# Loading each head pair's K and V in eight 512-row pieces instead of one

## What was changed

The load of K and the load of V of each head pair become eight loads each, of 512 key rows. Each piece has a key of its own, waits for the stores of its own rows alone (one `ksp`, four `vsp`), and a matmul reads the key of the piece that holds its key block. The number of bytes is the same.

```diff
         for w in range(C2):
             wsl = w % 2
-            kkw = kT_w[wsl].k()
-            kvw = v_w[wsl].k()
-            b.op("sync", lambda E, _w=w, _s=wsl: E.dma_start(
-                out=kT_w[_s].view(), in_=ksp_d[_w, :, :]),
-                reads=[f"ksp{g}" for g in range(0, S, 512)],
-                writes=[kkw], dma=True)
-            b.op("sync", lambda E, _w=w, _s=wsl: E.dma_start(
-                out=v_w[_s].view().rearrange("p (r c) -> p r c", r=RC),
-                in_=vsp_d[:, :, _w * 128:(_w + 1) * 128].rearrange(
-                    "r p c -> p r c")),
-                reads=[f"vsp{rc}" for rc in range(RC)],
-                writes=[kvw], dma=True)
+            kkw_keys = {}
+            kvw_keys = {}
+            for g in range(0, S, 512):
+                kk = kT_w[wsl].k(f"g{g}")
+                kkw_keys[g] = kk
+                b.op("sync", lambda E, _w=w, _s=wsl, _g=g: E.dma_start(
+                    out=kT_w[_s].ap(_g, _g + 512), in_=ksp_d[_w, :, _g:_g + 512]),
+                    reads=[f"ksp{g}"], writes=[kk], dma=True)
+                kv = v_w[wsl].k(f"g{g}")
+                kvw_keys[g] = kv
+                b.op("sync", lambda E, _w=w, _s=wsl, _g=g: E.dma_start(
+                    out=v_w[_s].ap(_g, _g + 512).rearrange(
+                        "p (r c) -> p r c", r=4),
+                    in_=vsp_d[_g // 128:_g // 128 + 4, :,
+                              _w * 128:(_w + 1) * 128].rearrange(
+                        "r p c -> p r c")),
+                    reads=[f"vsp{rc}" for rc in range(g // 128,
+                                                      g // 128 + 4)],
+                    writes=[kv], dma=True)
...
-                             reads=[kkw, kqT],
+                             reads=[kkw_keys[(kb // 4) * 512], kqT],
...
-                               _kvw=kvw):
+                               _kvw=kvw_keys[(kb // 4) * 512]):
```

## What the kernel has to compute

```python
xn = layernorm(x)
q, k, v = xn @ Wq.T + bq, xn @ Wk.T + bk, xn @ Wv.T + bv   # 16 heads of 64
q, k = rope(rmsnorm(q)), rope(rmsnorm(k))
scores = einsum('bqhd,bkhd->bhqk', q, k)
pattern = square(scores / 64) * causal          # no softmax
z = einsum('bhqk,bkhd->bqhd', pattern, v)
s = xn + z @ Wo.T
g = silu(top-2-of-8 mixture of experts on xn)
out = x + s * g
```

## Where the time went without the edit

| | before |
|---|---|
| measured time, median of 2 runs | 2440.47 us (2431.09 to 2449.85) |
| profiled execution, its own time | 2434.41 us |
| span of its slowest core (core 1) | 2432.8 us |
| busy TensorE / VectorE / ScalarE / GpSimd | 70% / 44% / 31% / 19% of the span |
| TensorE busy from 640 to 690 us | 46.15 of 50 us, granted clock 1.00 |
| TensorE busy from 690 to 740 us | 12.62 of 50 us, granted clock 0.60 |
| TensorE busy from 800 to 1500 us | 574.09 of 700 us, granted clock 0.62 |

### Its profile

How to read it: one execution, slowest core, us unless ns; L and a number is a source line. 1 busy time by engine, 2 the same in 40 slices (tenths; PEclk the granted TensorE clock), 3 DMA queues, 4 the chain that set the end, 5 groups by cost and what they waited for, 6 DMA issues and landing times.

```text
span 2432.8 us, 25339 instructions; the slowest of 8 cores (2409.8 to 2432.8 us)
## 1 busy us (share of the span) xinstructions
PE 1704.5 (70%) x6768; PEld 585.8 (24%) x6768; DVE 1072.6 (44%) x1636; ACT 764.7 (31%) x914; POOL 471.1 (19%) x322
## 2 busy tenths in 40 slices
PE   0103777887848888888778787887288688688785
PEld 0001333333321111112121211123133233233232
DVE  1103666656635455554545455531453343333332
ACT  0002444554434555555555655531000000000000
POOL 0000444553541111111111111110000300201103
PEclk9656898898975655655676757669589899898897
DMA  9996233223351011010101010026124534533532
GB/s 186 113 120 110 87 96 113 74 83 113 104 136 42 25 28 46 11 45 9 44 9 48 5 48 9 18 84 224 52 71 137 173 105 132 170 113 130 162 124 104
DMA packets 145106, 213.07 MB, mean 88 GB/s; under 512 B 57288, under 2 KB 86984, under 8 KB 143440
## 3 DMA queue, kind: packets, MB, share of 16 engines
q1 hardware_dynamic: 139104, 186.26, 24.3%
q0 software_dynamic: 5872, 25.20, 8.4%
HBM read 186.30 MB, written 67.11 MB: 104 GB/s over the span
## 4 chain that ended last, share of the span: by engine, by line
PE 34%; DMA 23%; DVE 14%; issue 8%; POOL 7%; ACT 6%; SPq 3%; another core or an unknown queue 3%; DVEq 0%; ACTq 0%; POOLq 0%
PE p L943 9%; PE p L757 9%; DMA s_abf<-webf 9%; DMA s_af<-x 7%; PE p L703 7%; ACT s_abf L716 4%; PE p L423 4%; POOL s_abf L725 4%; DVE s_abf L721 4%; DVE s_abf L731 3%; PE p L611 2%; DVE s_abf L741 2%; PE p L804 2%; POOL s_af L989 1%
## 5 line engine op out<-in xcount | busy, mean ns | idle before, releaser
L716 ACT ACTIVATE s_abf<-p 128x1024 bf16<-128x1024 f32 x480 | 488.4, 1024 | 431.9 <-PE p L757 382.4
L943 PE MATMUL p<-s_abf 128*128 128x512 bf16 x2048 | 504.6, 408 | 139.3 <-DMA s_abf<-webf 84.1
L757 PE MATMUL p<-s_abf 128*64 128x512 bf16 x1280 | 439.6, 570 | 42.8 <-DVE s_abf L741 38.4
L703 PE MATMUL p<-s_abf 64*128 64x512 bf16 x1280 | 354.3, 543 | 147.0 <-DVE s_abf L721 47.6
L954 DVE SCALAR_TENSOR_TENSOR s_af<-p,s_g_all,s_af 128x512 f32<-128x512 f32 x256 | 189.9, 749 | 287.6 <-PE p L943 287.1
L943 PEld LDWEIGHTS p<-s_abf 128*128 128x128 bf16 x2048 | 206.5, 103 | 427.9 <-issue 230.7
L725 POOL TENSOR_TENSOR s_abf<-s_abf 128x1024 bf16<-128x1024 bf16 x80 | 151.4, 1892 | 764.7 <-DVE s_abf L721 764.7
L741 DVE TENSOR_TENSOR s_abf<-s_abf,s_masks 128x1024 bf16<-128x1024 bf16 x256 | 170.1, 690 | 182.0 <-POOL s_abf L725 103.0
L423 PE MATMUL p<-s_abf 128*128 128x512 bf16 x768 | 192.8, 405 | 17.9 <-DVE s_af L460 15.5
L611 PE MATMUL p<-s_abf 128*128 128x512 bf16 x512 | 139.6, 422 | 69.4 <-DVE s_tiny L532 33.8
L757 PEld LDWEIGHTS p<-s_abf 128*64 128x64 bf16 x1280 | 100.3, 122 | 336.2 <-issue 334.9
(11 more groups left out here) (73 smaller groups left out, 1086.4 us busy)
## 6 DMA issues: line engine op xcount, KB each, us to landing
s_abf<-webf SPq DMA_DIRECT2D x32, 2048.0 KB, 9.5
s_af<-x SPq DMA_DIRECT2D x48, 512.0 KB, 4.9
webf<-we POOLq DMA_DIRECT2D x8, 2048.0 KB, 76.2
vsp<-s_abf SPq DMA_DIRECT2D x32, 256.0 KB, 2.1
xnsp<-s_abf SPq DMA_DIRECT2D x64, 128.0 KB, 2.1
ksp<-s_abf SPq DMA_DIRECT2D x8, 1024.0 KB, 4.6
s_abf<-vsp SPq DMA_DIRECT2D x8, 1024.0 KB, 6.9
s_abf<-ksp SPq DMA_DIRECT2D x8, 1024.0 KB, 5.3
```

The source lines that it names most:

```text
L703: _sp=sp, _ws=wsl: E.matmul(_sp[:, _u * QG:(_u + 1) * QG], kT_w[_ws].ap(_kb * 128, (_kb + 1) * 128, 64 * _u, 64 * _u + 64), qT_sl[_sl].ap( ...
L716: E.activation(_pat.ap(0, 2 * QG), _sp[:, 0:2 * QG], AF.Square),
L757: b.op("tensor", lambda E, _u=u: E.matmul(p01[64 * _u:64 * _u + 64, _u * QG:(_u + 1) * QG], v_w[_ws].ap(_kb * 128 + _u * 64, _kb * 128 + _ ...
L943: _pp=pp, _s=esl: E.matmul(_pp[:, 0:HW], xnT_dh.ap(_ki * SO + _rc * 128, _ki * SO + (_rc + 1) * 128), we_r[_s].ap(_ki * D + _h * HW, _ki * ...
```

## Expected

The prediction took TensorE's 33 us wait for the first pair's whole K at the hand-over as the limit; less 6 us of new waits, 27 us come off: 2440 - 27 = 2413 us, range 2388 to 2438 us.

## Timing with the edit

New time over old: 0.9809, so faster.

The changed kernel takes 2393.6 us (median of 11 runs, 2385.13 to 2439.64) against 2449.21 us (median of 10 runs, 2431.09 to 2471.97) of the kernel before: the ratio is 0.9809, with a 95% interval of 0.9769 to 0.9848. That is 47 us less, 37 to 57.

A forecast was written before the change was run, and what follows sets the result against it.

The forecast's parts named there:

- its own term: At the hand-over from the first stage to attention: 27 us come off the path to the end.
- The main cause: At the hand-over, TensorE stands 33.07 us for the whole first K; with pieces, first scores can follow the last rotation.
- The sum of the new waits: At the start of attention: 6 us of new waits set against the 33 us.
- the fifth piece of V: Wanted by the first group's second half; there some 10 us later if issues split evenly at about 1 to 2 us.
- The weaker case: VectorE's last-stage instruction on x stays ahead of attention's first mask; attention starts only about 8 us earlier, near 2432 us.
- A step that was wrong without harm: Before the hand-over, two loads of V hold SyncE's queue 16.49 us, so K's last store is issued only at 720.91 us.
- The way to slower: 112 more issues delay the queue; one exposed 6.9 us landing in each of seven later pairs costs 48 us: 2461 us.

## Afterwards

### Why the prediction was right

The prediction was 2413 us, from 27 us less at the hand-over from the first stage to attention, with 2388 to 2438 us as the range; 2393.6 us is in it. The mechanism is the one forecast and its own term came out close; the measured gain of 47 us (37 to 57) is larger because of terms that the sum did not have.

**The main cause is the one forecast.** The kernel before could not start attention until the whole K of the first head pair was loaded, and that load waited for the last store of K, held in SyncE's queue: TensorE stood 33.07 us. With pieces the first group of 512 queries takes K and V rows stored earlier. The hand-over, from the last rotation (the rope matmul that ends the first stage) to the first z matmul (pattern times V, in attention), took 36.45 us before and 7.40 us after, 29 us less. With pieces in the first two pairs alone the ratio to the kernel before was 0.9841 and the same 7.40 us; with pieces in the other six pairs alone it was 1.0002, and the wait was back at 32.4 us. So the cause is shown from both sides.

**The sum of the new waits.** The prediction put 6 us of new waits against the 33 and expected the fifth piece of V, wanted by the second half of the first group, to be the late one. It was: TensorE waits 4.00 us for it on the slowest core, and less on the others. A second wait was not foreseen: 3.13 us there, and 3.1 to 3.6 us on all eight cores, for VectorE behind a first mask that took 3.2 to 3.4 us, beside work of GpSimd, instead of 0.69. Together that is 7 us against the 6. The 29 us, in which the wait for VectorE is counted already, less the wait for V are 25 us, against 27 forecast. That the wait for V came out so near was partly luck: the prediction had the fifth piece some 10 us behind, at 1 to 2 us for each piece, but it landed 20.7 us after the first was issued, 18.6 us after its own issue; TensorE was late for it too, since its first z matmul came only at 716.71 us.

**What was not in the sum.** The medians of the cores' spans differ by 40 us (2416.25 against 2376.0), inside the 37 to 57 us of the ratio. Besides the 29 us, the first stage is 5.2 us shorter (460.75 against 455.55), attention 4.5 us (896.35 against 891.90, the wait for V included), and what follows attention some 4 us; what precedes the first rotation is some 2 us longer. The stretches of attention and behind it vary by as much and more among the other kernels, and I did not isolate them; so some 20 of the 47 us were not forecast, and of these only the 5 us of the first stage are traced to the change.

The 5 us of the first stage are the change's own. Four of them lie between the fourth and the fifth store of K: 84.0, 83.65 and 85.0 us in the three kernels that load K of the first pair whole, 79.5 to 80.1 us in the five that load it in pieces (medians over the cores). Between these two stores TensorE stood idle for 20.3 to 22.3 us on the cores of the kernel before and for 13.1 to 19.0 us on those of the changed one. On its cores 2 and 3 the time did not fall all the same (83.6 and 83.3 us): their granted clock there was 0.78 and 0.77, against 0.86 on the same cores before, and took back what the shorter waits gave. Core 3 is the slowest of that execution.

In the five kernels with K of the first pair in pieces, the first four pieces enter the builder's order ahead of a load of x, and the orders of VectorE and ScalarE change with it. Timeline of core 0 of the kernel before, VectorE, ScalarE and TensorE:

```profile
537.35 1.06 ACT L524 ACTIVATE s_af<-s_af 128x1024 f32<-128x1024 f32 x1 [5.63 <-DMA s_af<-x]
537.36 1.22 DVE L522 TENSOR_REDUCE s_tiny<-s_af 128x1 f32<-128x1024 f32 x1 [3.40 <-DMA s_af<-x]
538.49 0.68 DVE L622 TENSOR_TENSOR s_abf<-p,s_bv_bc 128x512 bf16<-128x512 f32 x1
...
539.32 1.89 PE L611 MATMUL p<-s_abf 128*128 128x512 bf16 x8 [2.39 <-DVE s_tiny L530]
...
540.34 0.74 DVE L446 SCALAR_TENSOR_TENSOR s_abf<-p,s_bqT,s_af 128x512 bf16<-128x512 f32 x1
```

and of core 0 of the kernel after, VectorE:

```profile
540.37 0.68 DVE L622 TENSOR_TENSOR s_abf<-p,s_bv_bc 128x512 bf16<-128x512 f32 x1
541.24 0.75 DVE L446 SCALAR_TENSOR_TENSOR s_abf<-p,s_bqT,s_af 128x512 bf16<-128x512 f32 x1 [0.18 <-ACT s_af L441]
543.84 1.22 DVE L522 TENSOR_REDUCE s_tiny<-s_af 128x1 f32<-128x1024 f32 x1 [1.85 <-DMA s_af<-x]
```

Before, VectorE's sum over x waits 3.40 us in front of the V bias, which was ready, and TensorE waits 2.39 us behind it; ScalarE waits 5.63 us for the same x in front of its steps for a Q normalization, which VectorE (L446) takes up after that. After, the V bias and the Q normalization go first and fill the wait. That the order does it is read from these rows and from the eight kernels; no run changed this order alone.

**The weaker case, VectorE behind the reload of x.** The last stage reads x again, and the prediction gave 2432 us if VectorE's instruction on the reloaded x stayed ahead of attention's masks; its 2413 us assumed, without a reason, that it would not. In the changed kernel it did not stay: it moved 22 instructions further back in VectorE's order and ran without a wait. That was luck, but the mechanism is real. With K of the first pair alone in pieces it stood 17.7 to 21.3 us and left a hand-over of 26.40 us; with both K and V of the first pair in pieces it stood 7.8 to 11.2 us a little later. The 29 us are thus three gates one behind the other, each found by opening the one before: the whole K (36.45 to 26.40 us), VectorE behind x (to 17.55 us, when the reload was also moved back), the whole V (to 7.40 us). The prediction priced the first and the third and had the second as a case of its own; that the order would open it was not foreseen.

**A step that was wrong without harm.** The prediction said that SyncE's queue, and in it the last store of K, is held by the two loads of V. When V of the second pair was moved behind the last store of K, with no load in pieces, the next load was held 15.85 us in its place, and the hand-over fell by 5 us only, to 31.05 us. One load of V, beside the load of the output weights, holds it.

**The way to slower.** The prediction priced 112 added issues at 48 us if each of the seven later pairs showed one landing of a load. With pieces in the later pairs alone the ratio was 1.0002: nothing showed. From 800 to 1500 us the DMA share of the changed kernel is 0.10, and the median piece lands in 2.7 us (K) and 3.0 us (V). The Trainium skill, page "DMA: Bandwidth & Descriptors", section "Measured (HBM→SBUF, 128 partitions, SWDGE, issued from GpSimd)", advises batching to 1 MiB and more for bandwidth. Pieces of 128 KB go against that, and the measured ratio says that in pairs 2 to 7, where nothing waits for the load, it did not matter.

### What to carry to other kernels

A load that names everything a stage has produced makes a barrier of it, whatever part of the data the first consumer wants; cut the load where the stages meet; elsewhere (here in pairs 2 to 7) cutting brought nothing and cost nothing. Behind such a wait look for the next ones before pricing it: here K, an engine parked on a prefetch for a much later stage, and V stood one behind the other, and opening the first alone gave 10 of the 29 us. Where a scheduler makes the instruction order, a load added or cut shifts the order of engines that never touch it, so compare the orders as well as the waits.

### What the runs showed of the hardware

A load of 1 MB of V in rows of 256 bytes, beside the load of the output weights (2 MB, issued by GpSimd), held SyncE's queue for some 16 us: 16.49 us for two whole loads, 15.85 us for the load of x behind a single one, 17.14 us for eight pieces. What stands behind it, a store that the next stage needs, leaves that much later, though its data is ready: on core 1 of the kernel before GpSimd had finished the last of K at 705.05 us, and the store left at 720.91 us. In the 690 to 740 us of the kernel before the packets of SyncE's queue took 45.6% of the DMA engines' time and those of GpSimd's queue 27.4%. The Trainium skill, page "DMA: Bandwidth & Descriptors", section "Issuing engines are not separate DMA queues", says that DMAs of all issuing engines share the same 16 DMA engines; these shares agree with that. The trace of the kernel before also has the same whole load of V without the weights' load beside it: in the six later pairs, on core 1, it landed in 6.5 to 7.7 us, against 18.5 us at the hand-over, and the next issue was held 2.4 to 4.2 us. So the short rows alone do not make the 16 us; no run here moved the weights' load away, so how much of them is its doing stays open.

The granted clock was low at the hand-over in both kernels, and came back sooner in the changed one. On core 1 of the kernel before it was 1.00 from 640 to 700 us and 0.50, the lower of its two levels of 1.2 and 2.4 GHz, from 705 to 790 us; TensorE had been busy for 2.06 of the 5 us up to 700 us and then stood from 701 to 734 us. On core 3 of the changed kernel it was 1.00 up to 705 us and 0.50 from 710 to 725 us. It fell there before the waits of 3.13 and 4.00 us, after the shorter waits around the last rotations, with TensorE busy for 2.52 of the 5 us from 705 to 710 us, so these two waits are not what brought it down. It was 1.00 again from 730 to 740 us, and 0.50 once more from 740 to 760 us. From 740 to 800 us the eight cores had 0.50 to 0.56 before and 0.59 to 0.74 after. Whether the 4.5 us that attention is shorter come from it is not shown.
